# Second attention: row maxima from two halves of 288 keys per query tile

## The edit

For each query tile the 576 keys are taken as two halves of 288: one product and one reduction for each half, the first half always in bank 2, the second always in bank 3. Before, each tile had one product over 512 token keys, and the context keys of the head's four tiles shared one bank (four products of 64 columns, one reduction of 128x256). A head has eight products and eight reductions now, in place of eight products and five reductions. They are spread over the head's five steps as 2, 1, 2, 1, 2. The join and its tile stay, over two tiles of partial maxima.

```diff
+NHALF = HG * TT * 2
+BHALF = G * NHALF
...
+def max_halves(i):
+
+    j, t = STEPS[i]
+    return [(j, s) for s in ((0, 1), (2,), (3, 4), (5,), (6, 7))[t]]
...
-        nm_main, nm_ctx, nm = nm_[:, 0:16], nm_[:, 16:32], nm_[:, 32:48]
+        nm_half, nm = [nm_[:, 0:16], nm_[:, 16:32]], nm_[:, 32:48]
...
 # VectorE
                 def max_step(nb, c, i):
-                    j, t = STEPS[i]
-                    dve.wait_ge(mm_full, at(0, nb, BSTEP, NSTEP * c + i + 1))
-                    if t < TT:
-                        dve.tensor_reduce(nm_main[:, TT * j + t:TT * j + t + 1], bank[2 + i % 2][:, :], AX_X, ALU.max,
-                                          negate=True).then_inc(mm_free, 1)
-                    else:
-                        dve.tensor_reduce(nm_ctx[:, TT * j:TT * j + TT],
-                                          bank[2 + i % 2][:, 0:TT * C].rearrange("p (q n) -> p q n", q=TT),
+                    for j, s in max_halves(i):
+                        q, half = divmod(s, 2)
+                        dve.wait_ge(mm_full, at(0, nb, BHALF, NHALF * c + 2 * TT * j + s + 1))
+                        dve.tensor_reduce(nm_half[half][:, TT * j + q:TT * j + q + 1], bank[2 + half][:, 0:NK // 2],
                                           AX_X, ALU.max, negate=True).then_inc(mm_free, 1)

                 def max_join(nb, c, pair):
-                    dve.wait_ge(mm_free, at(0, nb, BSTEP, NSTEP * c + NSTEP // 2 * (pair + 1)))
+                    dve.wait_ge(mm_free, at(0, nb, BHALF, NHALF * c + NHALF // 2 * (pair + 1)))
                     mine = slice(H // 2 * pair, H // 2 * (pair + 1))
-                    dve.tensor_tensor(nm[:, mine], nm_main[:, mine], nm_ctx[:, mine], ALU.min).then_inc(nm_ready, 1)
+                    dve.tensor_tensor(nm[:, mine], nm_half[0][:, mine], nm_half[1][:, mine], ALU.min).then_inc(nm_ready, 1)
...
 # TensorE
                 def max_step(nb, c, i):
-                    j, t = STEPS[i]
-                    if t == 0 and j % 2 == 0:
-                        wait_apart(pe, (stacked[c % 2][j // 2], at(0, nb, STACK, stack_count(c))))
-                    pe.wait_ge(mm_free, at(0, nb, BSTEP, NSTEP * c + i - 1))
-                    if t < TT:
-                        pe.matmul(bank[2 + i % 2][:, :], QS[0:ROWMAX, c % 2, j, t * P:(t + 1) * P],
-                                  KS[0:ROWMAX, c % 2, j, 0:S], start=True, stop=True).then_inc(mm_full, 1)
-                    else:
-                        for q in range(TT):
-                            op = pe.matmul(bank[2 + i % 2][:, q * C:(q + 1) * C], QS[0:ROWMAX, c % 2, j, q * P:(q + 1) * P],
-                                           KS[0:ROWMAX, c % 2, j, S:NK], start=True, stop=True)
-                        op.then_inc(mm_full, 1)
+                    for j, s in max_halves(i):
+                        if s == 0 and j % 2 == 0:
+                            wait_apart(pe, (stacked[c % 2][j // 2], at(0, nb, STACK, stack_count(c))))
+                        q, half = divmod(s, 2)
+                        pe.wait_ge(mm_free, at(0, nb, BHALF, NHALF * c + 2 * TT * j + s - 1))
+                        pe.matmul(bank[2 + half][:, 0:NK // 2], QS[0:ROWMAX, c % 2, j, q * P:(q + 1) * P],
+                                  KS[0:ROWMAX, c % 2, j, half * (NK // 2):(half + 1) * (NK // 2)],
+                                  start=True, stop=True).then_inc(mm_full, 1)
...
-                        wait_apart(pe, (mm_free, at(0, b, BSTEP, BSTEP)))
+                        wait_apart(pe, (mm_free, at(0, b, BHALF, BHALF)))
```

## The program it belongs to

```python
h = jnp.concatenate([x, latents], axis=1)          # x: 64 context rows, latents: 512 token rows
q = (latents @ q_w + q_b).reshape(b, k_len, NH, DH)
kv = (h @ kv_w + kv_b).reshape(b, p + k_len, NH, DH, 2)
kmat, v = (kv[..., 0], kv[..., 1])
attn = jnp.einsum('bkhd,bnhd->bhkn', q, kmat) / DH
attn = jnp.where(full_mask[:, None, None, :], attn, -jnp.inf)
attn = jax.nn.softmax(attn.astype(jnp.float32), axis=-1)
attn_out = jnp.einsum('bhkn,bnhd->bkhd', attn, v).reshape(b, k_len, H)
# then the output projection, a norm, an MLP with gelu, and the residual
```

## Baseline

| what | value |
|---|---|
| time, median of 3 runs | 1748.08 us (1745.1 to 1749.3) |
| span of the profiled execution | 1735.0 us |
| TensorE busy in the span | 1595.1 us (92%) |
| VectorE busy | 988.6 us (57%) |
| ScalarE busy | 693.3 us (40%) |
| GpSimd busy | 548.0 us (32%) |
| mean granted TensorE clock | 0.963 of full speed |
| chain that ended last, by engine | TensorE 77%, VectorE 8%, issue 5%, ScalarE 5%, DMA 2% |

### Its profile

How to read it: one execution, slowest core, us unless ns; L and a number is a source line. 1 busy time by engine, 2 the same in 40 slices (tenths; PEclk the granted TensorE clock), 3 DMA queues, 4 the chain that set the end, 5 groups by cost and what they waited for, 6 DMA issues and landing times.

```text
span 1735.0 us, 23377 instructions
## 1 busy us (share of the span) xinstructions
PE 1595.1 (92%) x7033; PEld 1196.1 (69%) x7033; DVE 988.6 (57%) x1625; ACT 693.3 (40%) x1275; POOL 548.0 (32%) x543
## 2 busy tenths in 40 slices
PE   4778787999999999799999999999987899999998
PEld 4667675767787878666666666666643677878886
DVE  4665656475333333477957886786888564333332
ACT  3443333332111111177837856783876341111110
POOL 3231235411304050543614433451476502222000
PEclk9888988999999999999999999999987999999999
DMA  5001104500101032723322423232231500000011
GB/s 187 4 31 44 55 31 140 212 19 13 37 12 36 0 109 76 220 94 103 100 83 74 133 65 112 88 107 78 95 90 44 212 13 31 18 24 24 0 49 48
DMA packets 60412, 126.19 MB, mean 73 GB/s; under 512 B 9990, under 2 KB 10379, under 8 KB 60323
## 3 DMA queue, kind: packets, MB, share of 16 engines
q1 hardware_dynamic: 53282, 102.13, 18.0%
q0 software_dynamic: 7040, 23.07, 4.2%
HBM read 90.25 MB, written 34.60 MB: 72 GB/s over the span
## 4 chain that ended last, share of the span: by engine, by line
PE 77%; DVE 8%; issue 5%; ACT 5%; DMA 2%; POOL 1%; SPq 0%; ACTq 0%; POOLq 0%; DVEq 0%
PE bank L2223 19%; PE bank L2235 19%; PE bank L2070 6%; PE bank L2106 4%; PE bank L2121 4%; PE bank L2066 3%; PE bank L2122 3%; PE bank L2083 3%; DVE RA L1378 3%; PE bank L2130 3%; PE bank L1892 2%; PE bank L1868 2%; PE bank L1943 2%; PE bank L1932 1%; PE bank L2087 1%
## 5 line engine op out<-in xcount | busy, mean ns | idle before, releaser
L2235 PE MATMUL bank<-W,RA 128*128 128x512 f32 x1536 | 378.0, 397 | 8.1 <-DVE RA L1378 7.9
L2223 PE MATMUL bank<-RA,W 128*128 (+1 forms) x1536 | 374.9, 396 | 2.7 <-issue 2.3
L2235 PEld LDWEIGHTS bank<-W,RA 128*128 128x128 f32 x1536 | 286.2, 188 | 79.9 <-DVE RA L1378 12.7
L2223 PEld LDWEIGHTS bank<-RA,W 128*128 128x128 f32 x1536 | 286.9, 188 | 74.9 <-issue 6.0
L928 POOL TENSOR_TENSOR RA<-FA,RA 128x512 fp32r<-128x512 f32 (+1 forms) x160 | 221.4, 1386 | 322.6 <-ACT FA L1197 322.1
L1270 ACT ACTIVATE FA<-bank,cols 128x512 f32<-128x512 f32 x128 | 88.2, 689 | 542.1 <-PE bank L2223 542.0
L1770 DVE CAST RA<-FA 128x512 fp32r<-128x512 f32 x128 | 62.3, 487 | 354.6 <-ACT FA L1270 354.4
L1378 DVE TENSOR_TENSOR RA<-FA,RA 128x512 fp32r<-128x512 f32 (+1 forms) x292 | 243.5, 834 | 8.2 <-ACT RA L1017 2.1
L1196 ACT ACTIVATE RA<-bank 128x512 fp32r<-128x512 f32 (+1 forms) x320 | 190.5, 595 | 116.1 <-PE bank L2106 113.5
L1617 DVE TENSOR_REDUCE FA<-bank 128x1 f32<-128x512 f32 x256 | 173.0, 688 | 67.0 <-PE bank L2083 59.1
L1197 ACT ACTIVATE FA<-bank 128x512 f32<-128x512 f32 (+1 forms) x320 | 189.3, 592 | 0.0
(11 more groups left out here) (154 smaller groups left out, 1819.2 us busy)
## 6 DMA issues: line engine op xcount, KB each, us to landing
RA<-k_parts SPq DMA_DIRECT2D x96, 144.0 KB
FA<-after_layer SPq DMA_DIRECT2D x12, 1024.0 KB, 5.9
RA<-q_parts SPq DMA_DIRECT2D x96, 128.0 KB
k_parts<-FA SPq DMA_DIRECT2D x16, 576.0 KB, 3.0
after_att<-FA SPq DMA_DIRECT2D x32, 256.0 KB, 2.0
q_parts<-FA SPq DMA_DIRECT2D x16, 512.0 KB, 2.6
raw<-in_L_xattn_mlp_w_dram POOLq DMA_DIRECT2D x32, 256.0 KB, 3.4
RA<-after_att SPq DMA_DIRECT2D x10, 512.0 KB, 6.9
```

What stands on the lines that cost most here:

```text
L2223: op = pe.matmul(bank[FC1_BANK[i]][:, :], W[:, slot, a, k, i * P:(i + 1) * P], yT_[:, ds(b * (2 * KT * S) + (d * KT + k) * S, S)], start=( ...
L2235: op = pe.matmul(bank[4 + t][:, :], gs[:, a, i, t * P:(t + 1) * P], W[:, slot + 1, d, i, :], start=(i == 0 and a == 0 and d == 0), stop=(i ...
```

## Measured

The edit cost 1.1% of the run time.

| | before | after |
|---|---|---|
| time, median (range) | 1746.59 us (1743.24 to 1749.30, 4 runs) | 1764.68 us (1757.56 to 1769.49, 4 runs) |
| ratio, 95% interval | | 1.0114 [1.0089, 1.0140] |
| span of the profiled execution | 1735.0 us | 1755.7 us |
| TensorE / VectorE busy | 1595.1 / 988.6 us | 1607.0 / 985.0 us |
| mean granted TensorE clock | 0.963 | 0.956 |

A forecast was written before the change was run, and what follows sets the result against it. TensorE was taken to bound most of the second attention. A 7 to 9 us gain, less 5 us where VectorE is fuller and 6 us of stalls, summed to about +3 us: 1750 us, range 1734 to 1770.

The forecast's parts named there:

- slower the likeliest of three: Chances given for the whole kernel: 0.32 faster, 0.27 within 0.3%, 0.41 slower.
- Its sum, +3 us: Whole kernel: TensorE's kept gain set against VectorE's losses and TensorE's stalls, about +3 us, no clear change.
- A 288-column product takes 0.13 to 0.14 us, so 11 to 16 us leave TensorE: Second attention's maxima on TensorE: eight products save 0.17 to 0.25 us a head, 11 to 16 us over 64 heads.
- A reduction of 288 takes about 453 ns: Maxima on VectorE: at 1.05 ns an element, eight reductions add 0.45 us a head, 29 us in all.
- VectorE's busy share rises from 78 to 84 per cent: Second attention: the added reductions raise VectorE from 78 to about 84 per cent busy.
- 7 to 9 us of TensorE's gain would be kept: Projections fill only about 12 of 20 steps; ScalarE holds the others, so 7 to 9 us gained.
- 5 us lost where VectorE is the fuller engine: Last batch's third group with two heads at once, and steps with token transposes: 5 us lost.
- Stalls of 0.1 us a head at the turn from one head to the next, 6 us: Two halves, then two more, need reductions one step old; TensorE stalls about 0.1 us a head, 6 us.
- The strongest way to the other side: VectorE stays ahead of TensorE, nothing stalls, and most of the 11 to 16 us arrive, giving 1736 us.

## Looking back

### Why the range held and the sum did not

The prediction said 1750 us, no clear change, with slower the likeliest of three; the change took 1764.68 against 1746.59 us. The range of 1734 to 1770 held it, but it is 36 us wide, twice the change that came. Its sum, +3 us, was too small by some 15 us.

**The main cause of the slowdown is distance: a product of the maxima waits for a reduction that was only just issued.** Two banks hold two halves, and a bank is free again when its half has been reduced. Where several halves are issued close together, TensorE has to stop for VectorE. From each product of the maxima to TensorE's next product it was 111.9 us in all, against 98.8 before; the attention stretch grew by 18.1 us.

- 10.1 us were lost in two short places, and there separate runs show the cause. Where three halves are issued together, the third product waits for the first's reduction. That is so in the prologue (22.2 to 26.0 us) and in the last batch's group that takes two steps of maxima at once (34.8 to 41.0 us). With the halves set apart by other products, and VectorE's work unchanged, these two places took 20.6 and 36.1 us, 56.7 together against 57.0 before and 67.0 in the change, and the time fell from 1.0114 to 1.0055 of the kernel before. With 19.5 us of busy time taken off VectorE instead (985.0 to 965.5 us), they stayed at 25.4 and 41.5 us.
- 8.0 us were lost in the other fifteen groups, and there the cause is only in part shown. The table has where they lie: the time from one score product to the next, summed over these groups by the step of a head, as the difference from the kernel before. The first, third and fifth steps issue two halves each, so a head's first step follows right behind two others.

| us against the kernel before | first step | second | third | fourth | fifth | sum |
|---|---|---|---|---|---|---|
| the change | +10.0 | -0.2 | +6.0 | -3.8 | -4.0 | +8.0 |
| the change, low halves of context steps on GpSimd | +9.6 | -0.9 | +0.9 | -6.9 | -3.7 | -1.0 |
| the change, halves set apart, join early | +8.0 | +3.6 | -0.3 | -0.2 | -4.6 | +6.3 |
| the kernel before, one more reduction in a head's second step | +2.7 | -0.2 | 0.0 | +1.1 | +3.6 | +7.2 |

The change lost 16 us in the first and third steps and gained 8 in the others. Relieving VectorE left the first steps as they were, so their loss is not VectorE's load. With the halves set apart they were 8.0 us longer, but 3.6 us of that was TensorE's transposes waiting for joins (0.5 in the change); what remains, an estimate of 4.4 against 9.5 us, speaks for distance. The third steps came back with either edit. VectorE's added reductions, 29 us of them, were a rival cause. One more reduction of 422 ns a head in the kernel before did cost 7.2 us in these groups. But 7.0 of them lay in the last and first steps of a group, not where the change lost its time, and it made VectorE 24 us busier, while the change made it only 2.0 us busier in the stretch.

Much of the 6.2 us in the double group came by way of the clock. The granted clock fell to 0.50 some 10 us into the group in both kernels, and stayed there for some 14 us before and 27 us after. Over eight kernels the group took some 0.35 us more for each us at half clock (30.5 us with none, 41.5 us with 31), so an estimate of 5 of the 6.2 us is clock. Both kernels that issue three halves together there have the longest stays, 27 and 31 us, against 0 to 17 in the other six; that the stops themselves held the clock down is likely, and not shown.

Point by point:

- *A 288-column product takes 0.13 to 0.14 us, so 11 to 16 us leave TensorE*: the size was right where nothing waits, 0.135 us, 13 us. With their waits the products took 13 us more than before. The Trainium skill (TensorE: Matmul & The Clock Gate, LDWEIGHTS) has a weight load last its columns divided by 1.2, in ns, which makes 107 ns for 128 columns; from the start of each of the four 64-column products of before, which have such loads, to the next product's start it is 0.03, 0.11, 0.11 and 0.11 us, so in three of the four gaps the trace agrees.
- *A reduction of 288 takes about 453 ns*: right, 453 ns.
- *VectorE's busy share rises from 78 to 84 per cent*: wrong; it went to 79.7. The low halves on VectorE fell from 876 to 736 ns at the same time.
- *7 to 9 us of TensorE's gain would be kept*: too much, as far as the runs tell. With three of four context products left out of the kernel before, some 21 us left TensorE, the stretch fell by 9.8 us and the time by 7.3. Scaled to 13 us that is an estimate of 4.5 to 6 us.
- *5 us lost where VectorE is the fuller engine*: mis-sized, and for the double group of the last batch the mechanism was another. That group lost 6.2 us, and taking work off VectorE did not help it (41.5 us), while setting the halves apart did (36.1 us, and 34.0 in an earlier form).
- *Stalls of 0.1 us a head at the turn from one head to the next, 6 us*: the mechanism was there, and the term was too small. A pair of products took 0.48 us in place of 0.27 at such a turn, and the first steps became 10.0 us longer in the fifteen groups alone. The larger stall, a third half in the same step, was not seen in the schedule, nor the prologue at all: 3.8 us.
- *The strongest way to the other side, 1736 us with VectorE ahead and nothing stalling*: it did not come. With the halves set apart everywhere the kernel was still at 1.0055 of before.

What stays open: the loads of the maxima waited 39.4 us for reductions in place of 6.6, but most of that hides behind running products, and how the 8.0 us of the fifteen groups divide between distance and VectorE's load was not settled. Three of these groups also differ in clock from run to run.

### What to carry to other kernels

When a large buffer is replaced by more and smaller ones, count how many steps lie between a producer's use of a bank and the consumer's last release, at the densest place of the schedule (prologue, doubled steps) and not in the steady state alone. Time taken off the busiest engine is worth less than itself (a third to a half here), and work added to the second busiest engine is not free, though that engine is busy 78% of the time: 27 us of it cost 8.8 us of the stretch. Put a small join that others wait for ahead of anything that can push it into a long operation of the engine that it contends with.

### What the hardware showed that was not expected

The join, a 128x8 operation on VectorE with two inputs in SBUF, took 0.17 us in the kernel before at a place where it took 1.11 us once a reduction stood ahead of it, and in the long case it ended together with GpSimd's running operation, 1088.68 against 1088.66 us. The Trainium skill (SBUF — State Buffer, Who interferes with whom) says that a VectorE instruction with two inputs in SBUF contends with a GpSimd instruction that reads SBUF, and calls the port pair that they share an exclusive lock; the trace agrees. Moving the join by 0.3 us against GpSimd's work was enough to run into it.

In the profile where the halves were set apart with the join early, the same happened: the join took 1.13 us from 1171.60 to 1172.73 us while GpSimd's two operations ran to 1172.71.

```profile
1169.71 3.00 POOL L946 TENSOR_TENSOR RA<-FA,RA 128x512 fp32r<-128x512 f32 x2
...
1171.60 1.13 DVE L1642 TENSOR_TENSOR FA<-FA 128x8 f32<-128x8 f32 x1
```
